# An attention, recurrence and expert kernel on one core: second half of stage 1 in other banks, its contexts copied out by ScalarE, one dim of eight normalised at once

### What does this kernel compute?

```
x = x + attn(cond(x, cond_1024))            # both attentions
x = x + ffn(recurrence(x, cond_1024))       # a gated recurrence, then 8 experts, top 2

cond:  q = x Wq + bq ; k, v from cond (one token per batch, 16 heads of 8)
       scores[n, h] over the 16 heads / sqrt(8), softmax, context = scores v
       context.transpose(0, 2, 1).reshape(b, s, 128) @ Wo + bo
attn:  q softmax over a head's 8 dims, k = elu(k) + 1, cumulative sums over heads,
       divided by the cumulative k, then projected
recurrence over the 128 positions:  gates = sigmoid([x_t, h] W + b),
       memory = x_t Wx + b + gate * (h Wh + b), h = o h + (1 - o) tanh(memory)
ffn:   router, top 2 of 8, relu squared experts, weighted sum
```

### What does the change do?

1. **Banks.** The scores of units 8 to 15 go to `MEM, Z, MEM, Z, MEM, HID, OUT, HID`; their contexts all to `ATT`. The waits of the three bias instructions follow: `gates_bias(0)` waits for 12 reduced units, `memory_bias(0)` for 13, `x1_bias(0)` for 15, where they waited for 16, 15 and for all 16 normalised contexts. `smax` gets four buffers, so that `largest` can run ahead.
2. **Contexts.** ScalarE copies the 288 columns of a unit from PSUM into the new `craw` (`context_raw`). `context(u)` waits for the copy of the unit before it, in place of its `normalise`.
3. **Normalising.** For u from 8, `inverse_sum` reads `craw` and writes `crec`, and `normalise` multiplies dim 0 alone, 32 columns, both operands in SBUF. The other seven dims are done by GpSimd, one at the end of iterations 0, 4, 8 to 24 (`normalise_rest`, 256 columns each). `qkv_of(4d + 2)` waits for dim d.
4. **Orders.** The four ramps are written anew: the scores run further ahead, `sum_heads` of tile 0 stands among them, the normalising behind them, `sum_heads` of tile 1 ahead of `normalise(15)`. Twelve `fill` matmuls fewer stand between `qkv_of(0)` and `qkv_of(2)`; those among tile 0's steps go from 3, 2, 1 to 2, 2, 2. GpSimd's `outer(0, 0, 1)` stands behind `weigh(0, 0, 0)`. `att_T(0)` stands ahead of `context(13)`, which waits for `att_out(0)`.
5. **The end.** In TensorE's `finale`, `x_rows(31, 1)` moves from before `hidden(31, 1, 0)` to behind `experts_out(30, 1)`.

```diff
         def scores_bank(u):
-            return Z if u % 2 else QKV if u < QUADS else MEM
+            if u < QUADS:
+                return Z if u % 2 else QKV
+            return (MEM, Z, MEM, Z, MEM, HID, OUT, HID)[u - QUADS]
...
-            return OUT if u >= QUADS else ATT if u % 2 else HID
+            return ATT if u >= QUADS or u % 2 else HID
...
+            def normalise_rest(d):
+                if d == 1:
+                    pool.wait_ge(c_rec, 2 * QUADS)
+                pool.tensor_tensor(CTX[:, d * H + HALF:(d + 1) * H, :].rearrange("p h b -> p b h"), craw[:, :, d, :], crec[:, :, :], ALU.mult)\
+                    .then_inc(c_rest, 1)
...
+                if t % 4 == 0 and t // 4 + 1 < D:
+                    normalise_rest(t // 4 + 1)
...
-                at_least(pe, c_sb, u if u >= QUADS else u - 1)
+                if u <= QUADS:
+                    at_least(pe, c_sb, u if u == QUADS else u - 1)
+                else:
+                    pe.wait_ge(c_raw, u - QUADS)
+                if u == FIRST_ATT + 1:
+                    pe.wait_ge(aT_sb, 1)
...
+                if t > 2 and t % 4 == 2:
+                    pe.wait_ge(c_rest, t // 4)
...
             def att_T(t):
+                if t < 2:
+                    pe.wait_ge(c_raw, QUADS if t else FIRST_ATT + 1 - QUADS)
...
+            def context_raw(u):
+                g = u % QUADS
+                act.wait_ge(c_ps, u + 1)
+                act.activation(craw[:, GROUP * g:GROUP * (g + 1), :, :].rearrange("p b d h -> p (b d h)"), context_bank(u)[:, 0:288], ACT.Copy)\
+                    .then_inc(c_raw, 1)
...
                 if t == 0:
-                    act.wait_ge(c_sb, 2 * QUADS)
+                    act.wait_ge(s_sub, 15)
...
             def inverse_sum(u):
...
+                    b = GROUP * (u - QUADS)
+                    dve.wait_ge(c_raw, u + 1 - QUADS)
+                    dve.reciprocal(crec[:, b:b + GROUP, :], craw[:, b:b + GROUP, D, :]).then_inc(c_rec, 1)
...
+                if u >= QUADS:
+                    b = GROUP * g
+                    dve.tensor_tensor(CTX[:, a:a + HALF, b:b + GROUP].rearrange("p h j -> p j h"), craw[:, b:b + GROUP, 0, :],
+                                      crec[:, b:b + GROUP, :], ALU.mult).then_inc(c_sb, 1)
+                    return
...
-                x_rows(31, 1)
                 hidden(31, 1, 0)
...
+                x_rows(31, 1)
                 hidden(31, 1, 1)
```

More of the change, by code:

```diff
@@ L101, in adaln_attention_recurrence_moe @@
         kbd = sb("kbd", [P, B, H, H])
-        smax = sb("smax", [P, 2, GROUP * HALF])
+        smax = sb("smax", [P, 4, GROUP * HALF])
+        craw = sb("craw", [P, B, D + 1, HALF])
+        crec = sb("crec", [P, B, HALF])
         ssub = sb("ssub", [P, 2, GROUP * HALF, H])
@@ L576, in ramp @@
                 scores(13)
+                scores(14)
+                context(9)
+                probs_T(11)
                 context(10)
-                probs_T(11)
-                scores(14)
+                qkv_of(1)
                 context(11)
-                att_T(0)
[L582 to L586, removed]
+                scores(15)
+                probs_T(12)
+                probs_T(13)
+                context(12)
+                probs_T(14)
+                att_T(0)
                 context(13)
-                probs_T(14)
-                fill(2, HID)
+                probs_T(15)
                 context(14)
-                probs_T(15)
-                fill(2, HID)
+                fill(1, HID)
                 context(15)
+                project_out(0)
                 fill(3, HID)
-                project_out(0)
                 qkv_of(2)
@@ L602, in ramp @@
                 step_memory(0, 0, 0)
-                fill(3, HID)
+                fill(2, HID)
                 step_gates(0, 0, 1)
@@ L608, in ramp @@
                 step_memory(0, 0, 2)
-                fill(1, HID)
+                fill(2, HID)
                 att_T(1)
@@ L880, in ramp @@
                 qkv_out(0, 0)
[L881 to L885 removed]
+                probs_out(8)
+                exps(9)
+                exp_qk(0, 0)
+                probs_out(9)
+                exps(10)
+                qkv_bias(1)
+                context_raw(8)
+                probs_out(10)
+                gates_bias(0)
+                exps(11)
+                context_raw(9)
+                probs_out(11)
+                context_raw(10)
                 qkv_out(1, 1)
[L887 to L889 removed]
                 exps(12)
[L891 to L904 removed]
+                context_raw(11)
+                exps(13)
+                probs_out(12)
+                exps(14)
+                probs_out(13)
+                x1_bias(0)
+                context_raw(12)
+                memory_bias(0)
+                probs_out(14)
+                exp_qk(1, 1)
+                att_out(0)
+                exps(15)
+                context_raw(13)
+                probs_out(15)
+                qkv_bias(2)
+                context_raw(14)
+                context_raw(15)
                 x1_out(0, 0)
```

105 lines of the change are left out of this document (43 added, 62 removed).

### Where does the old version spend its time?

One profiled execution on the slowest core, in us unless ns is written; L12 is line 12 of the kernel. 1 busy time (PEld: TensorE's weight loads), 2 busy tenths in 40 slices (PEclk: granted clock), 3 DMA queues, 4 the chain that ended last, 5 costly groups with the idle time before them and its releaser, 6 DMA issues.

```text
span 372.9 us, 9070 instructions
## 1 busy us (share of the span) xinstructions
PE 358.7 (96%) x2528; PEld 301.9 (81%) x2528; DVE 319.2 (86%) x1160; ACT 292.6 (78%) x1136; POOL 258.2 (69%) x272
## 2 busy tenths in 40 slices
PE   6999999989999999999999999999999999999985
PEld 5689788658888888888888888888888888888873
DVE  3467897999999999999999999999999999998530
ACT  3555445568898999998999999899999989877764
POOL 4898341688777777777777777777777777777000
PEclk9999999999999999999999999999999999999999
DMA  7500000000000000000000000000000000000000
GB/s 237 202 2 0 4 0 3 0 3 1 9 10 8 10 7 11 10 11 10 10 8 10 9 9 9 8 10 8 9 8 10 8 11 9 9 9 7 10 9 14
DMA packets 7442, 6.76 MB, mean 18 GB/s; under 512 B 736, under 2 KB 6112, under 8 KB 7392
## 3 DMA queue, kind: packets, MB, share of 16 engines
q1 hardware_dynamic: 6816, 5.84, 5.0%
q10 hardware_dynamic: 576, 0.35, 0.3%
HBM read 4.09 MB, written 2.10 MB: 17 GB/s over the span
## 4 chain that ended last, share of the span: by engine, by line
PE 78%; DVE 13%; issue 4%; ACT 2%; DMA 1%; ACTq 0%; DVEq 0%; POOL 0%
PE bank L388 68%; PE bank L532 7%; DVE kvs L1095 3%; DVE mem L1135 1%; DMA XT<-in_x_t_dram 1%; PE bank L434 1%; DVE att L1104 1%; DVE rden L1087 1%; PE bank L489 1%; DVE h L1155 1%; DVE CTX L1023 1%; DVE bank L1147 1%; PE bank L481 1%; DVE bank L1140 1%; DVE ssub L1008 1%
## 5 line engine op out<-in xcount | busy, mean ns | idle before, releaser
L345 POOL TENSOR_TENSOR qc<-kvs,qn 128x512 f32<-128x512 f32 x64 | 81.4, 1273 | 53.1 <-DVE kvs L1095 52.7
L388 PEld LDWEIGHTS bank<-h,gwh 128*128 128x128 f32 x512 | 67.7, 191 | 20.8 <-DVE h L1155 16.8
L333 POOL TENSOR_TENSOR kv<-kv,qkv 128x512 f32<-128x512 f32 x64 | 80.0, 1273 | 0.2
L1095 DVE TENSOR_TENSOR_SCAN kvs<-bank,kv 128x256 f32<-128x256 f32 x128 | 79.7, 665 | 0.4 <-POOL kv L333 0.3
L840 ACT ACTIVATE hid<-bank,gw 128x128 f32<-128x128 f32 x256 | 76.8, 371 | 3.1 <-ACT gw L862 0.4
L388 PE MATMUL bank<-h,gwh 128*128 128x32 f32 x512 | 72.3, 264 | 3.5 <-DVE h L1155 3.4
L388 PE MATMUL bank<-rw,h 128*128 128x392 f32 (+2 forms) x192 | 74.9, 472 | 0.0
L388 PE MATMUL bank<-w,hsq 128*128 128x128 f32 x512 | 64.5, 279 | 0.7 <-ACT hsq L850 0.7
L388 PEld LDWEIGHTS bank<-w,hsq 128*128 128x128 f32 x512 | 59.9, 192 | 1.4 <-ACT hsq L850 1.4
L388 PE MATMUL bank<-h,whw 128*128 128x64 f32 x256 | 53.0, 289 | 0.0
L869 ACT ACTIVATE gt<-bank 128x64 f32<-128x64 f32 x128 | 29.9, 233 | 25.5 <-PE bank L388 24.3
(11 more groups left out here) (113 smaller groups left out, 704.2 us busy)
## 6 DMA issues: line engine op xcount, KB each, us to landing
out_dram<-res SPq DMA_DIRECT2D x32, 64.0 KB
XT<-in_x_t_dram SPq DMA_DIRECT2D x7, 256.0 KB, 5.3
rw<-in_rw_dram SPq DMA_DIRECT2D x1, 516.0 KB, 5.2
w<-in_w_dram SPq DMA_DIRECT2D x1, 512.0 KB, 5.9
XT<-in_x_t_dram ACTq DMA_DIRECT2D x1, 256.0 KB, 5.0
aw<-in_aw_dram SPq DMA_DIRECT2D x1, 192.0 KB, 4.2
gwx<-in_gw_dram SPq DMA_DIRECT2D x1, 128.0 KB, 4.6
gwh<-in_gw_dram SPq DMA_DIRECT2D x1, 128.0 KB, 4.4
```

Of the source, the lines that this page charges most:

```text
L333: pool.tensor_tensor(kv[:, a * D:b * D, :].rearrange("p (d e) h -> p d e h", d=D // 2), kv[:, D * D + a:D * D + b, :].unsqueeze(2).broadca ...
L345: pool.tensor_tensor(qc[:, a:b, :, :], kvs[:, a * D:b * D, :].rearrange("p (d e) h -> p d e h", d=D // 2), qn[:, p, a:b, :].unsqueeze(2).b ...
L388: return pe.matmul(dst, w, rhs, start=start, stop=True, skip_group_check=True)
L1095: dve.tensor_tensor_scan(flat(kvs[:, a:b, :]), scan_mask, flat(kv[:, a:b, :]), 0.0, ALU.mult, ALU.add).then_inc(kv_sum, 1)
```

### What were the times without the change?

| | us |
|---|---|
| median of 3 executions | 379.13 |
| the three | 379.33, 379.13, 374.61 |
| the profiled execution, its time | 374.6 |
| its span, first to last instruction | 372.9 |
| busy: TensorE, weight loads | 358.7 (96%), 301.9 (81%) |
| busy: VectorE, ScalarE, GpSimd | 319.2 (86%), 292.6 (78%), 258.2 (69%) |

### Faster or slower?

Faster: a run takes 0.57% less time than it did.

The changed kernel takes 374.52 us in the median of 20 executions, the kernel before 376.70 us in 20 (one of these took 589 us and stays out of the ratio): ratio 0.9943, 95% interval 0.9923 to 0.9963, that is 2.1 us less (1.4 to 2.9). By the bound of 2% that is no difference; the forecast said so at 0.84. The time forecast was 375.9 with a range of 369.0 to 378.6. The saving forecast was 3.2 us, a little more than the interval allows. The profiled execution took 372.02 us, span 370.3.

A forecast was written before the change was run, and what follows sets the result against it. It took VectorE's chain through normalise(15) to bound the ramp and TensorE the middle tiles. Ramp 2.2 plus end 1.0 made 3.2 us, so 379.1 - 3.2 = 375.9 us, range 369.0 to 378.6.

The forecast's parts named there:

- What bounds it: Middle tiles run at TensorE's pace, 9.05 us each; only the ramp ahead, through normalise(15) on VectorE, and the end can move.
- Part 1: Second half of the ramp: eight smaller normalises save VectorE 3.3 us; eight ScalarE copies of 0.42 us are added.
- Part 2: Ramp in the new order: add_dims(0) ends at 55.2, 7.2 us of VectorE work follow, normalise(15) ends at 62.3.
- Part 3: Ramp: three normalises with both operands in SBUF wait 1.8 us for GpSimd products; qkv_of(2) comes 2.2 us earlier, bounds 1.4 to 4.0.
- rival A: Ramp: nothing waits for shared operands, VectorE through at 62.3, 5.0 us gained in all, 374.1 us; chance 0.27.
- Rival B: Ramp: reciprocals wait too, or context and copy rounds exceed 1.55 us; net gain 1.6 us, 377.5 us; chance 0.18.
- the 1.4 us to spare: Ramp: the context and copy chain ends at 60.9, hidden behind VectorE's 62.3.
- Part 4: Behind qkv_of(2): same order to the recurrence, normalise_rest at 0.74 us covered in the loop; cost 0, the shift stays.
- Part 5: End: hidden(31) and tile 30's transposes no longer queue behind x_rows(31); 1.0 us saved, bounds 0.7 and 1.1.
- Rival C: Last 8 us of the ramp: with fewer fills TensorE's clock halves, 4 us lost, 379.9 us; chance 0.06.
- Its own signs of being wrong: VectorE not last to finish in the ramp, all normalises short, or the granted clock dipping before 70 us.
- The footing: Base time: 379.1 us, the median of three executions; the profiled one took 374.6 us.

The follow-up runs named there:

- psum_rec: after_spares with the reciprocals of units 9 to 15 written to PSUM and copied to SBUF behind normalise(15); 372.00 us, ratio to before 0.9871.
- after_spares: The changed kernel with six unread matmuls of 128 columns added in two gaps of tile 1; 372.07 us, ratio to before 0.9860.
- after_again: The changed kernel once more, with no edit, for another profile; 374.09 us, ratio to before 0.9950.
- both_fills: after_spares with three more unread matmuls in the ramp's waits, written to ATT, HID and HID; 371.40 us, ratio to before 0.9857.
- before_end: The kernel before with only x_rows(31, 1) moved behind experts_out(30, 1), as in the change; 375.90 us, ratio to before 0.9981.
- after_few_fills: The changed kernel without the six unread fill matmuls among tile 0's steps; 375.58 us, ratio to before 0.9951.

### Why was the prediction right, and where it was not?

- **What bounds it: right.** The middle tile is 9.05 us as before; from tile 2 to `x_rows(30)` nothing was lost (after is 0.47 us shorter there, for a reason that stays open), and what stood before 66 us moved the span.
- **Part 1: right.** The normalises that meet nothing take 150 to 210 ns (forecast 196), the copies 410 (420).
- **Part 2: half right.** `add_dims(0)` ends at 56.03; with after's 0.96 us later start taken off that is 55.07, forecast 55.2. The 7.2 us of VectorE's work behind it was too much: psum_rec has 6.8 from there to the end of `normalise(15)`, 0.69 of it waiting, so 6.1. The step that failed is adding start-to-start times of before. In psum_rec's rows `key_sums` and `query_sum` take 0.47 us for 0.75, the eight normalises 0.97 for 1.28, the eight reciprocals 2.24 for 2.48, `less_max(1)` 0.11 for 0.3.
- **Part 3: the mechanism right, its price on the path too high.** Waits of 1.14 - 0.3 and 0.48 - 0.2, 1.1 us in all, stand in after's profile, some 2 us in after_spares'; forecast 1.8. Taking them away moved the end by 0.3 us against after and 1.1 against after_spares, because the copy of `context(13)` was next in line. `qkv_of(2)` came 3.99 and 3.15 us earlier (after, and after_again, partly at half the clock), where I took 2.2 within bounds of 1.4 and 4.0: rival A's size in one, between the two in the other, with the wait there and not absent as A had it. That the first equals A's 4.0 is chance: there the shorter work made up for the waits.
- **Rival B** did not come about as a whole: the context and copy rounds took 1.63 us (forecast 1.55), the reciprocals did not wait (332 ns). But TensorE's end fell together with VectorE's, 63.24 and 63.13, so the 1.4 us to spare were not there once the fills are counted. The forecast laid out `project_out(0)` and left out the three fills behind it.
- **Part 4: right in its parts, wrong in its conclusion.** 3.64 us from `qkv_of(2)` to the first step (3.56), `normalise_rest` 746 ns (740) and no cost in the loop. But "the shift stays" failed: up to tile 1 it did, then tile 1 took 1.6 us of it in the profile, nearly all at half the clock.
- **Part 5: the size off.** 0.73 to 0.76 us for 1.0, near the lower bound of 0.7. The second square came 0.84 us closer to the first, not 1.06.
- **Rival C** had the mechanism and a chance of 0.06. I looked for the fall in the last 8 us of the ramp, and weighed it as all or nothing at 4 us. It happens in most executions (none of 32 had a mean over 0.995, that of the profile with the fall in tile 1), in the ramp and in tile 1, and costs about 3 us in the median; before pays some of that too. This is the term missing from the sum. Undisturbed the kernels are some 4.5 us apart: the 26 executions of before at a mean of 0.998 or more, in the comparisons above, have a median of 375.90, and both_fills 371.40. The clock takes about 3 us from after and 0.8 from before (376.70), which leaves 2.3 of the 4.5.
- **Its own signs of being wrong.** Two of the three came, one by a hair: VectorE was not the last to finish in the ramp (63.13 against TensorE's 63.24), and in after_again the clock fell before 70 us. The normalises were not all short.
- **The footing, and luck.** 379.13 was the median of three; over 20 executions it is 376.70. The forecast time came out 1.4 us from the measured one because a base 2.4 too high and a saving 1.0 too large partly cancelled. The saving itself was near, 3.2 for 2.2, because a gain forecast too small (4.5 undisturbed) met a loss that was left out (2.3). Both are luck.

### What carries over to other kernels?

Where TensorE waits in short turns, the work taken off it may not be free: look at the granted clock behind every stretch with many such waits, in several executions, before counting a gain from a sparser ramp. Unread matmuls in just those waits were worth 3 us here, more than the change itself brought. And the price of a wait on the path is what is left after the next thing in line: an operand moved to PSUM ended every collision, and bought 1.1 us against an execution with 2 us of such waits and 0.3 against one with 1.1, and no time that can be told.

### What was not expected of the hardware?

- The clock fell to 1.2 GHz with no wait of TensorE over 1.4 us in front of it: in after the waits ahead of it were 0.45 and 1.37 us, with 0.63 us of work between 78 and 80 us. The same kernel fell there and in the ramp in one profile, only there in the other. Before, with waits of 0.46 and 1.22 us there, kept the clock in one profile; with 0.45 and 1.23 us it lost it in that of before_end.
- A VectorE instruction of 0.2 us stood for up to a whole GpSimd product of 1.27 us, and twice in a row in one execution of the same order (2.27 us for two), once in another (1.14 for two). With a third long one in the latter (0.48) the waits come to 2.0 us in the one and 1.1 in the other: they differ between executions by 0.9 us.
- One fall cost 1.4 to 2.9 us at the first step of tile 2: 1.4 in after and 1.8 in after_few_fills against both_fills (t 46.51 and 46.93 for 45.09), 2.9 in before_end against before. The four executions of after_few_fills at 0.991 were not spared: the profiled one, 372.1 us, is among them.
